# Odd chunks' differences moved from GpSimd to VectorE in the fine and final sweeps

## The chip, the cores and the metric

The kernel runs on all eight cores of one Trainium2 chip. Cores 0, 2, 4 and 6 each take one row of the batch, the others run the same program on zeros. The time is the device time in microseconds of the slowest core; smaller is better.

## The reference

For each of four batch rows (512 steps by 512 features) a first layer adds an attention-weighted block sum, projected, to the input and normalizes; a GRU then runs over the 512 steps, and its states are added to its input:

```python
x = x + _L0_cond_ref(x, 1, L0_cond_rms_weight, cond_2048, L0_cond_Wk, L0_cond_Wo, L0_cond_ln_gamma, L0_cond_ln_beta)
x = x + _L1_cond_ref(cond_2048, x, L1_cond_W_ih, L1_cond_W_hh, L1_cond_b_ih, L1_cond_b_hh)
...
def cell(h, x):
    gi = x @ W_ih + b_ih
    gh = h @ W_hh + b_hh
    i_r, i_z, i_n = jnp.split(gi, 3, axis=-1)
    h_r, h_z, h_n = jnp.split(gh, 3, axis=-1)
    r = jax.nn.sigmoid(i_r + h_r)
    z = jax.nn.sigmoid(i_z + h_z)
    n = jnp.tanh(i_n + r * h_n)
    h_new = (1.0 - z) * n + z * h
```

## The kernel before

The GRU isn't stepped. All 512 states are guessed and improved in sweeps: with the states of the sweep before as input, the gates of all steps come from matmuls, and the recurrence `h = z * h + (1 - z) * n`, linear once z and n are known, is one scan instruction along time. There are 12 sweeps: one from the input alone, five coarse (fp16 states), one "mid" that computes the products afresh with the low halves of the weights, four fine and one final. The fine and final sweeps keep the mid sweep's products as a base and add only what the change of the states since then contributes: the difference `d16 = states - at_mid` in fp16, multiplied by the fp16 weights. At the end the kernel counts how many states moved by less than a bound; only if some did not settle does a slow loop run.

A sweep has eight items, each one chunk of 128 features for one half of time (256 steps): (half, chunk) in the order (0,0) (0,1) (1,0) (1,1) (0,2) (0,3) (1,2) (1,3). Items are numbered through, 0 to 95: mid 48 to 55, fine 56 to 87, final 88 to 95. An odd item has an odd chunk. An item multiplies the four chunks of its own half; a chunk that was made three or more items earlier in the same sweep is taken from this sweep, else from the sweep before (BEHIND = 3). The chunks are multiplied in the order in which they were made, so that the newest comes last.

One fine item, engine by engine (lines of the kernel before):
- TensorE: four matmuls that load the base of the gates r and n through a unit matrix (809, 811), then for each of the four chunks a wait for its difference and three matmuls r, n, z (820): 16 matmuls of 128x256.
- ScalarE: reset gate, a sigmoid of PSUM (398, `reset_gate`); update gate and its complement (410, 411, `update_gate`); `seed`, a copy of the base of z into the PSUM bank of a later item (423); `tanh` (429). In the final sweep also `far` (440) and `squared` (450), which belong to the check of the result.
- VectorE: reset gate times product (605, `reset_product`), plus the input's part (611, `argument`), the scan (633, `recurrence`); in the final sweep the count of settled states (650, `settled`), and at the end the output sums (656).
- GpSimd: the addend (1 - z) * n (311, `addend`), the difference (321, `change`), in the mid sweep the low part of the base (303), in the final sweep the movement (333).

Each engine's order is fixed when the program is built: `steps` gives every operation the key item + lag, with one lag for each kind of sweep (coarse, mid, fine, whole), and sorts. The fine lag holds for the final sweep too. Engines execute in that order and wait for counters of what they need. GpSimd counts its differences in `d_ready`; a matmul waits for a count of it. On GpSimd the fine order is addend(k+1), difference(k), addend(k+2), ...; on VectorE product(k), argument(k), scan(k-1); on ScalarE reset(k), update(k), seed(k+2), tanh(k).

Of the kernel before, what the change touches and what calls it, by code (L numbers as in the profile page):

```python
# [21 lines left out]
ALU = mybir.AluOpType  # L22
# [11 lines left out]
N_FINE = 4  # L34
# [13 lines left out]
def cond_resid_gru(nc, x, h0, q, rms_w, wkT, woT, ln_g, ln_b, w_ih, w_hh, b_ih, b_hh, out):  # L48
# [11 lines left out]
    with ExitStack() as ctx:  # L60
# [99 lines left out]
        def y_of(n):  # L160
# [6 lines left out]
         y_ready, stats_ready, mv_ready, std_ready, rstd_ready, xg_ready, x1_ready, x1_turned, x1T_ready, starts,  # L167
         brz_ready, whh16_ready, whh_low_ready, at_mid_ready, rn_done, z_done, z_ready, seeded, grz_ready, r_ready, gi16_ready,
         base_high_ready, base_low_ready, ident16_made, rhn_ready, base_n_ready, npre_ready, n_ready,
         add_ready, h_ready, d_ready, moved_ready, sq_ready, still_ready, still_sum, still_read, flag_ready,  # L170
         out_turned, out_ready, out_stored, warm_ready, r_products, r_grz, r_rz, r_rhn, r_npre, r_n, r_add, r_new,
         r_moved, r_sq, r_still, r_h, r_sum, r_read, r_turned, r_out, r_stored) = [sem(n) for n in (
            "wk_in wo_in wih_in whh_in rows_in norm_in bias_in id_zero id_made consts sel_made q_made beta_wide gamma_wide "
# [3 lines left out]
            "std_ready rstd_ready xg_ready x1_ready x1_turned x1T_ready starts brz_ready whh16_ready "  # L177
            "whh_low_ready at_mid_ready rn_done z_done z_ready seeded grz_ready r_ready gi16_ready "
            "base_high_ready base_low_ready ident16_made rhn_ready base_n_ready npre_ready n_ready add_ready "
            "h_ready d_ready moved_ready sq_ready still_ready still_sum still_read flag_ready out_turned "  # L180
            "out_ready out_stored warm_ready r_products r_grz r_rz r_rhn r_npre r_n r_add r_new r_moved r_sq "
            "r_still r_h r_sum r_read r_turned r_out r_stored").split()]

# [10 lines left out]
        def chunk(i):  # L194
            return ORDER[i % ITEMS][1]
# [13 lines left out]
        def item_of(i, h):  # L209

            return same_sweep(i, h) - (0 if renewed(i, h) else ITEMS)
# [46 lines left out]
        def columns_read(i):  # L258

            s = seg(i)  # L260
            return slice(s.start + 1 if s.start else 0, min(s.stop + 1, T))

        def differs(i):

            return kind(i) in (MID, FINE) or kind(i) == FINAL and chunk(i) < 2

        with nc.Block() as block:
# [16 lines left out]
            @block.gpsimd  # L284
            def _(pool):
                pool.memset(ident[:], 0.0).then_inc(id_zero, 1)
                pool.wait_ge(id_zero, 1)
                pool.affine_select(out=ident[:], in_=ident[:], compare_op=ALU.not_equal, fill=1.0, base=0,
                                   pattern=[[-1, P]], channel_multiplier=1).then_inc(id_made, 1)

                def narrowed(i):

                    if kind(i) == INPUT:
                        pool.wait_ge(grz_ready, i + 1)
                        pool.tensor_copy(gi16[chunk(i)][:, :, seg(i)], gi[:, chunk(i), 0:2, seg(i)]  # L295
                                         ).then_inc(gi16_ready, 1)

                def low_part(i):

                    if kind(i) == MID:  # L300
                        c, s = chunk(i), seg(i)
                        pool.wait_ge(base_high_ready, i % ITEMS + 1)
                        pool.tensor_tensor(base_low[:, c, :, s], grz[:, i % SLOTS], base_high[:, c, :, s],
                                           ALU.subtract).then_inc(base_low_ready, 1)

                def addend(i):
                    pool.wait_ge(n_ready, i + 1)
                    pool.wait_ge(z_ready, i + 1)
                    if i >= SLOTS:
                        pool.wait_ge(h_ready, i - SLOTS + 1)  # L310
                    pool.tensor_tensor(add[:, i % SLOTS, :], zc[:, i % SLOTS, :], nt[:, i % SLOTS, :], ALU.mult  # L311
                                       ).then_inc(add_ready, 1)

                def change(i):

                    s = seg(i)
                    if differs(i):
                        pool.wait_ge(h_ready, i + 1)
                        pool.wait_ge(steps_far, 2)
                        cols = slice(s.start + 1, s.stop + 1)  # L320
                        pool.tensor_tensor(d16[(i // ITEMS + 1) % 2][:, chunk(i), cols],  # L321
                                          states_out(i)[:, chunk(i), cols], at_mid[:, chunk(i), cols], ALU.subtract
                                          ).then_inc(d_ready, 1)

                def movement(i):

                    if kind(i) == FINAL:
                        m, s = i % ITEMS, seg(i)
                        cols = slice(s.start + 1, s.stop + 1)
                        pool.wait_ge(h_ready, i + 1)  # L330
                        if m >= 2:
                            pool.wait_ge(sq_ready, m - 1)
                        pool.tensor_tensor(moved[:, m % 2, :], h_fin[:, chunk(i), cols], h_cur[:, chunk(i), cols],
                                           ALU.subtract).then_inc(moved_ready, 1)

                for i, step in steps((2.2, 2.75, 2.5, 2.5), (4.05, 3.5, 3.6, 4.2), (1.65, 2.1, 3.3, 1.6),
                                    (2.25, 3.2, 2, 1.75), (3.6, 3.7, 3.8, 3.7)):
                    (addend, change, narrowed, low_part, movement)[step](i)

            @block.scalar  # L340
            def _(act):
# [89 lines left out]
                def far(i):  # L431

                    if kind(i) == FINAL:
                        m, s = i % ITEMS, seg(i)
                        if m == 0:
                            act.wait_ge(d_ready, ITEMS * (N_FINE + 1))
                            act.wait_ge(steps_far, 2)
                        if m >= 2:
                            act.wait_ge(far_ready, m - 1)
                        act.activation(far_sq[:, m % 2, :], d16[i // ITEMS % 2][:, chunk(i), s], ACT.Square,  # L440
                                       accum_out=far_n[:, m:m + 1]).then_inc(far_ready, 1)
# [14 lines left out]
                    act.activation(whh_low_n[h // 2][:, h % 2, :], whh_diff[h % 2][:, GATE_N, :], ACT.Copy,  # L456
                                   scale=WEIGHTS_LOW).then_inc(whh_low_ready, 1)

                for i, step in steps((1, 1.3, 1.2, 1.3), (1.6, 2.15, 1.75, 1.3), (2.2, 2.65, 1.95, 2.2),
                                    (2.4, 1.85, 5.3, 2.9), (4.2, 4.55, 4.3, 3.85), (0, -0.35, -0.2, 0)):  # L460
                    (reset_gate, update_gate, tanh, far, squared, seed)[step](i)
                    if step != 2:
                        continue
                    if 3 <= i < 3 + C:
                        low_weights_scaled(i - 3)
                    if i == 0:
                        for n in range(N // SEGS, N):
                            x1_out(n)
                    elif i <= C:

                        act.wait_ge(whh_in, 16 * C)
                        act.copy(whh16[:, i - 1, :], whh_sb[:, i - 1, :]).then_inc(whh16_ready, 1)

            @block.vector
            def _(dve):
# [149 lines left out]
                def recurrence(i):  # L625
# [5 lines left out]
                    else:  # L631
# [2 lines left out]
                                           add[:, i % SLOTS, :], states[:, chunk(i), s.start:s.start + 1],  # L634
                                           ALU.mult, ALU.add).then_inc(h_ready, 1)

                def small_states(i):

                    if next_is_mid(i):
                        cols = columns_read(i)  # L640
                        dve.wait_ge(h_ready, i + 1)
                        dve.tensor_scalar(at_mid_small[:, chunk(i), cols], at_mid[:, chunk(i), cols],
                                          1.0 / WEIGHTS_LOW, None, ALU.mult).then_inc(at_mid_ready, 1)
# [12 lines left out]
                    dve.tensor_tensor(o_sb[:, n, :], x1[:, n, :], out_banks[n][:], ALU.add).then_inc(out_ready, 1)  # L656

                last = TOTAL - 1
                for i, step in steps((0.3, 1, 1.6, 1), (0.75, 1.45, 1.3, 1.3), (2.35, 3.15, 2.95, 2.3),
                                    (1.25, 1.85, 1.45, 1.8), (2.87, 3.18, 2.73, 4.35), (5, 5.35, 5, 4.4)):  # L660
                    if i == last and step in (1, 2):

                        output(step - 1)
                    (preactivations, reset_product, recurrence, argument, small_states, settled)[step](i)
                    if step == 2 and i < 2 + C:
                        if 2 <= i:
                            low_weights_made(i - 2)
                    if i == last and step == 2:
                        for n in range(N // SEGS, N):
                            output(n)  # L670
# [9 lines left out]
            def _(pe):  # L680
# [65 lines left out]
                def products(i):  # L746
# [67 lines left out]
                    for n, h in enumerate(in_order(i)):  # L814
                        if kind(i) == COARSE:
                            pe.wait_ge(h_ready, item_of(i, h) + 1)
                        else:
                            pe.wait_ge(d_ready, item_of(i, h) + 1 - ITEMS * SWEEPS.index(MID))
                        for g in (GATE_R, GATE_N, GATE_Z):
                            last = pe.matmul(places[g], whh16[:, h, columns(g)], states_of(i, h)[:, h, s],  # L820
                                             start=False, stop=(n == C - 1), skip_group_check=True)
                            if g in ends and n == C - 1:
                                last.then_inc(ends[g], 1)
# [169 lines left out]
```

## Time and profile before

| | us |
|---|---|
| median of 3 runs | 249.45 (248.80 to 249.81) |
| the profiled execution | 248.82 |
| its span on the slowest core (core 6) | 247.1 |
| mid sweep, from TensorE's side | about 141 to 161 |
| fine sweeps | about 161 to 222 |
| final sweep and end | about 222 to 247 |

| engine | busy us | share of the span |
|---|---|---|
| TensorE | 237.4 | 96% |
| VectorE | 187.0 | 76% |
| ScalarE | 171.6 | 69% |
| GpSimd | 117.4 | 48% |

Busy time is a mean over stages with different limits, so a change in one stage is read from that stage's own rows. TensorE's matmuls are pipelined, and its busy time hides short waits; those show in the weight loads and in the distance from one item's first matmul to the next. In the rows, PE is TensorE, PEld its weight loads, DVE VectorE, ACT ScalarE, POOL GpSimd.

### The profile page before, as it was taken

Reading aid. Unit: us, or ns where it says so; the run is one execution under the profiler, and the core shown is the slowest. Engines: PE = TensorE matmul, PEld = TensorE weight load, DVE = VectorE, ACT = ScalarE, POOL = GpSimd, SP = SyncE. Lnnn points to the kernel's source line nnn. Section 1 sums busy time; section 2 is a strip of 40 time slices with the busy share of each in tenths; the row PEclk is TensorE's granted clock in tenths of the full one; section 3 lists DMA queues with packets and bytes.
Section 4 is the critical chain, followed back from the end, with each engine's and each line's share of the span. In section 5 each row is a group of like instructions: output and inputs, shape, how many; then the busy total and the mean of one; then the engine's idle time right before and its main releaser. Section 6 shows DMA issues by size and latency. Waiting matters only on the chain.

```text
span 247.1 us, 5243 instructions; the slowest of 8 cores (243.3 to 247.1 us)
## 1 busy us (share of the span) xinstructions
PE 237.4 (96%) x1744; PEld 188.5 (76%) x1744; DVE 187.0 (76%) x412; ACT 171.6 (69%) x503; POOL 117.4 (48%) x170
## 2 busy tenths in 40 slices
PE   8899999999999999999999999987999999999992
PEld 3222388888888888888888888866888888888781
DVE  1144665336676999999999989877888888888885
ACT  2016042464886887777777768896888888898982
POOL 1000000231232444444444429998767777677971
PEclk9998589999999999999999999999999999999998
DMA  6999920000000000000000000000000000000013
GB/s 134 304 348 338 323 92 0 0 3 0 1 0 0 3 0 4 1 4 0 3 0 3 1 1 3 0 3 0 1 4 0 3 1 4 0 3 0 0 48 127
DMA packets 3087, 10.87 MB, mean 44 GB/s; under 512 B 738, under 2 KB 738, under 8 KB 2804
## 3 DMA queue, kind: packets, MB, share of 16 engines
q1 hardware_dynamic: 2592, 10.49, 13.1%
q8 instruction: 14, 0.23, 0.4%
q10 hardware_dynamic: 468, 0.05, 0.2%
q14 instruction: 13, 0.11, 0.1%
HBM read 9.49 MB, written 1.05 MB: 43 GB/s over the span
## 4 chain that ended last, share of the span: by engine, by line
PE 72%; DVE 13%; ACT 5%; issue 4%; DMA 3%; POOL 3%; SPq 1%; ACTq 0%; POOLq 0%; DVEq 0%
PE p_rn L820 24%; PE p_z L820 11%; PE p_rn L790 11%; PE p_z L790 6%; DMA x_sb<-x 3%; PE p_rn L811 3%; PE p_rn L809 3%; DVE p_rn L602 2%; DVE p_rn L611 2%; DVE h L633 2%; PE p_rn L686 2%; PE p_rn L802 2%; PE p_z L802 1%; PE p_z L711 1%; ACT y L394 1%
## 5 line engine op out<-in xcount | busy, mean ns | idle before, releaser
L311 POOL TENSOR_TENSOR add<-wo_sb,x_sb 128x256 f32<-128x256 f32 x96 | 69.8, 727 | 69.7 <-ACT x_sb L429 51.8
L820 PE MATMUL p_rn<-d,whh 128*128 128x256 f16 x320 | 56.0, 273 | 2.8 <-POOL d L321 2.8
L820 PE MATMUL p_rn<-h,whh 128*128 128x256 f16 x320 | 54.8, 273 | 0.0
L429 ACT ACTIVATE x_sb<-p_rn 128x256 f32<-128x256 f32 x96 | 36.7, 382 | 12.3 <-DVE p_rn L599 4.4
L820 PE MATMUL p_z<-d,whh 128*128 128x256 f16 x160 | 43.6, 272 | 0.0
L820 PE MATMUL p_z<-h,whh 128*128 128x256 f16 x160 | 43.6, 272 | 0.0
L398 ACT ACTIVATE wk_sb<-p_rn 128x256 f32<-128x256 f32 x80 | 30.7, 384 | 14.8 <-PE p_rn L820 14.3
L611 DVE TENSOR_TENSOR p_rn<-p_rn,gi 128x256 f32<-128x256 f32 x88 | 38.0, 431 | 2.8
L820 PEld LDWEIGHTS p_rn<-d,whh 128*128 128x128 f16 x320 | 29.6, 98 | 11.4 <-POOL d L321 8.1
L633 DVE TENSOR_TENSOR_SCAN h<-p_z,h,add 128x256 f16<-128x256 f32 x48 | 35.8, 745 | 0.1
L820 PEld LDWEIGHTS p_rn<-h,whh 128*128 128x128 f16 x320 | 31.0, 98 | 4.2 <-DVE h L633 0.3
L411 ACT ACTIVATE p_z<-p_z 128x256 f32<-128x256 f32 x80 | 32.0, 400 | 0.0
L633 DVE TENSOR_TENSOR_SCAN h_cur<-p_z,h_cur,add 128x256 f32<-128x256 f32 x40 | 29.7, 741 | 2.0 <-POOL add L311 2.0
L410 ACT ACTIVATE wo_sb<-p_z 128x256 f32<-128x256 f32 x80 | 30.9, 386 | 0.0
L295 POOL CAST gi_sb<-gi 128x512 f16<-128x512 f32 x8 | 4.9, 609 | 53.5 <-DVE gi L578 53.5
L790 PE MATMUL p_rn<-x1T,wih_sb 128*128 128x256 f32 x128 | 29.0, 380 | 0.0
L321 POOL TENSOR_TENSOR d<-h_cur,h 128x256 f16<-128x256 f32 x40 | 26.9, 673 | 0.6 <-DVE h_cur L633 0.4
L790 PEld LDWEIGHTS p_rn<-x1T,wih_sb 128*128 128x128 f32 x128 | 24.2, 190 | 3.4 <-issue 0.2
L605 DVE TENSOR_TENSOR p_rn<-p_rn,wk_sb 128x256 f32<-128x256 f32 x40 | 17.2, 431 | 9.7 <-ACT wk_sb L398 9.3
L602 DVE SCALAR_TENSOR_TENSOR p_rn<-p_rn,bhh_sb,wk_sb 128x256 f32<-128x256 f32 x48 | 22.6, 471 | 2.5 <-ACT y L394 2.2
L811 PE MATMUL p_rn<-wih_sb,ident 128*128 128x256 f16 x80 | 19.6, 273 | 0.0
L809 PE MATMUL p_rn<-wih_sb,ident 128*128 128x256 f16 x80 | 19.6, 272 | 0.0
(155 smaller groups left out, 392.5 us busy)
## 6 DMA issues: line engine op xcount, KB each, us to landing
wih_sb<-w_ih SPq DMA_DIRECT2D x4, 768.0 KB, 16.1
whh_sb<-w_hh SPq DMA_DIRECT2D x4, 768.0 KB, 22.6
x_sb<-x SPq DMA_DIRECT2D x4, 256.0 KB, 4.7
wk_sb<-wkT SPq DMA_DIRECT2D x1, 1024.0 KB, 9.6
wo_sb<-woT SPq DMA_DIRECT2D x1, 1024.0 KB, 12.4
out<-xb SPq DMA_DIRECT2D x4, 256.0 KB, 2.1
norm_rows<-ln_b ACTq DMA_DIRECT2D x1, 2.0 KB
norm_rows<-ln_g ACTq DMA_DIRECT2D x1, 2.0 KB
```

Of the source, the lines that this page charges most:

```text
L311: pool.tensor_tensor(add[:, i % SLOTS, :], zc[:, i % SLOTS, :], nt[:, i % SLOTS, :], ALU.mult).then_inc(add_ready, 1)
L398: act.activation(rs[:, i % SLOTS, :], products_r(i), ACT.Sigmoid).then_inc(r_ready, 1)
L410: act.activation(zc[:, i % SLOTS, :], pre, ACT.Sigmoid, scale=-1.0)
L411: act.activation(update(i), pre, ACT.Sigmoid).then_inc(z_ready, 1)
L429: act.activation(nt[:, i % SLOTS, :], products_n(i), ACT.Tanh).then_inc(n_ready, 1)
L602: dve.scalar_tensor_tensor(out=products_n(i), in0=products_n(i), scalar=b_n, in1=r, op0=ALU.add, op1=ALU.mult).then_inc(rhn_ready, 1)
L611: dve.tensor_tensor(products_n(i), products_n(i), gi[:, chunk(i), GATE_N, seg(i)], ALU.add).then_inc(npre_ready, 1)
L633: dve.tensor_tensor_scan(states[:, chunk(i), s.start + 1:s.stop + 1], update(i), add[:, i % SLOTS, :], states[:, chunk(i), s.start:s.start ...
L790: last = pe.matmul(places[g], wih_sb[:, h, columns(g)], x1T[:, h, s], start=(h == 0 and g != GATE_N), stop=(h == C - 1), skip_group_check= ...
L809: pe.matmul(places[g], ident16[:], base_high[:, c, KEPT[g], s], start=(g != GATE_N), stop=False, skip_group_check=True)
L811: pe.matmul(places[g], ident16[:], base_low[:, c, KEPT[g], s], start=False, stop=False, skip_group_check=True)
L820: last = pe.matmul(places[g], whh16[:, h, columns(g)], states_of(i, h)[:, h, s], start=False, stop=(n == C - 1), skip_group_check=True)
```

## The change

The differences of odd chunks in the fine and final sweeps are made by VectorE, with its own counter `d_vector`; those of even chunks, and all of the mid sweep, stay on GpSimd, with `d_pool`. A waiting engine waits for the counter of the engine that made the difference. The fine lags of all three engines are set anew; those of coarse, mid and input sweeps stay.

```diff
+        def on_vector(i):
+            return chunk(i) % 2 == 1 and kind(i) != MID
+
+        def d_wait(engine, i):
+            for counted, mine in ((d_pool, False), (d_vector, True)):
+                n = sum(differs(j) and on_vector(j) == mine for j in range(i + 1))
+                if on_vector(i) == mine:
+                    engine.wait_ge(counted, n)
...
-                    if differs(i):
+                    if differs(i) and not on_vector(i):
                         pool.wait_ge(h_ready, i + 1)
...
-                                          ).then_inc(d_ready, 1)
+                                          ).then_inc(d_pool, 1)
...
-                for i, step in steps((2.2, 2.75, 2.5, 2.5), (4.05, 3.5, 3.6, 4.2), (1.65, 2.1, 3.3, 1.6),
-                                    (2.25, 3.2, 2, 1.75), (3.6, 3.7, 3.8, 3.7)):
+                for i, step in steps((2.2, 2.75, 2.5, 2.5), (4.05, 3.5, 3.95, 4.2), (1.65, 2.1, 3.3, 1.6),
+                                    (2.25, 3.2, 2.5, 1.75), (3.6, 3.7, 3.8, 3.7)):
                     (addend, change, narrowed, low_part, movement)[step](i)
...
-                            act.wait_ge(d_ready, ITEMS * (N_FINE + 1))
+                            for j in (i - 1, i - 2):
+                                d_wait(act, j)
...
-                for i, step in steps((1, 1.3, 1.2, 1.3), (1.6, 2.15, 1.75, 1.3), (2.2, 2.65, 1.95, 2.2),
-                                    (2.4, 1.85, 5.3, 2.9), (4.2, 4.55, 4.3, 3.85), (0, -0.35, -0.2, 0)):
+                for i, step in steps((1, 1.3, 0.85, 1.3), (1.6, 2.15, 1.75, 1.3), (2.2, 2.65, 1.95, 2.2),
+                                    (2.4, 1.85, 6.35, 2.9), (4.2, 4.55, 4.3, 3.85), (0, -0.35, -1.2, 0)):
                     (reset_gate, update_gate, tanh, far, squared, seed)[step](i)
...
+                def change(i):
+                    s = seg(i)
+                    if differs(i) and on_vector(i):
+                        dve.wait_ge(h_ready, i + 1)
+                        cols = slice(s.start + 1, s.stop + 1)
+                        dve.tensor_tensor(d16[(i // ITEMS + 1) % 2][:, chunk(i), cols],
+                                          states_out(i)[:, chunk(i), cols], at_mid[:, chunk(i), cols], ALU.subtract
+                                          ).then_inc(d_vector, 1)
...
-                for i, step in steps((0.3, 1, 1.6, 1), (0.75, 1.45, 1.3, 1.3), (2.35, 3.15, 2.95, 2.3),
-                                    (1.25, 1.85, 1.45, 1.8), (2.87, 3.18, 2.73, 4.35), (5, 5.35, 5, 4.4)):
+                for i, step in steps((0.3, 1, 2.45, 1), (0.75, 1.45, 1.3, 1.3), (2.35, 3.15, 3.3, 2.3),
+                                    (1.25, 1.85, 1.45, 1.8), (2.87, 3.18, 4.28, 4.35), (5, 5.35, 5, 4.4),
+                                    (3, 3, 3.4, 3)):
...
-                    (preactivations, reset_product, recurrence, argument, small_states, settled)[step](i)
+                    (preactivations, reset_product, recurrence, argument, small_states, settled, change)[step](i)
...
-                            pe.wait_ge(d_ready, item_of(i, h) + 1 - ITEMS * SWEEPS.index(MID))
+                            d_wait(pe, item_of(i, h))
```

## Rows read from the trace of the kernel before

**Rows 1.** The page, part 1: busy us, share of the span, instructions.

```profile
PE 237.4 (96%) x1744; PEld 188.5 (76%) x1744; DVE 187.0 (76%) x412; ACT 171.6 (69%) x503; POOL 117.4 (48%) x170
```

**Rows 2.** Windows: length, busy PE, PEld, DVE, ACT, POOL, clock, DMA share, GB/s.

```profile
186.00:201.00 15.00, 15.00 (x134) 12.43 (x131) 12.60 (x26) 13.10 (x42) 11.26 (x17) 1.00 0.01 2
...
231.00:237.00 6.00, 5.43 (x49) 4.36 (x46) 5.26 (x15) 6.00 (x24) 5.59 (x9) 1.00 0.01 3
```

**Rows 3.** Waits of the weight loads, 171 to 232 us: total us, times, longest.

```profile
PEld p_rn L820 <- POOL d L321: 4.9, 17, 0.7
```

**Rows 4.** Timeline: first matmul of items 73, 74, 75 (start us, us, what).

```profile
194.20 0.27 PE L809 MATMUL p_rn<-wih_sb,ident 128*128 128x256 f16 x1
...
195.95 0.27 PE L809 MATMUL p_rn<-wih_sb,ident 128*128 128x256 f16 x1
...
197.84 0.27 PE L809 MATMUL p_rn<-wih_sb,ident 128*128 128x256 f16 x1
```

**Rows 5.** The same timeline: from item 72's reset gate to item 74's.

```profile
194.29 0.38 ACT L398 ACTIVATE wk_sb<-p_rn 128x256 f32<-128x256 f32 x1 [0.17 <-PE p_rn L820]
...
194.70 0.43 DVE L605 TENSOR_TENSOR p_rn<-p_rn,wk_sb 128x256 f32<-128x256 f32 x1 [0.35 <-ACT wk_sb L398]
...
195.17 0.43 DVE L611 TENSOR_TENSOR p_rn<-p_rn,gi 128x256 f32<-128x256 f32 x1
...
195.51 0.74 DVE L633 TENSOR_TENSOR_SCAN h_cur<-p_z,h_cur,add 128x256 f32<-128x256 f32 x1
195.63 0.38 ACT L429 ACTIVATE x_sb<-p_rn 128x256 f32<-128x256 f32 x1
...
196.10 0.72 POOL L311 TENSOR_TENSOR add<-wo_sb,x_sb 128x256 f32<-128x256 f32 x1 [0.54 <-ACT x_sb L429]
...
196.78 0.67 POOL L321 TENSOR_TENSOR d<-h_cur,h 128x256 f16<-128x256 f32 x1
...
197.50 0.11 PEld L820 LDWEIGHTS p_rn<-d,whh 128*128 128x128 f16 x2 [0.25 <-POOL d L321]
...
197.94 0.38 ACT L398 ACTIVATE wk_sb<-p_rn 128x256 f32<-128x256 f32 x1 [0.17 <-PE p_rn L820]
```

**Rows 6.** The chain that ended last: first and last of 16 late matmul pairs.

```profile
171.92 0.39 PE p_rn L820 x2
...
226.77 0.39 PE p_rn L820 x2
```

**Rows 7.** Groups of instructions: busy us, mean ns, idle before.

```profile
L621 DVE TENSOR_TENSOR h_cur<-whh_sb,whh 128x512 f32<-128x512 f32 x6 | 3.7, 679 | 0.0
```

**Rows 8.** Timeline at the start of the fine sweeps, ScalarE, GpSimd, VectorE.

```profile
163.91 0.38 ACT L398 ACTIVATE wk_sb<-p_rn 128x256 f32<-128x256 f32 x1
164.17 0.39 ACT L429 ACTIVATE x_sb<-p_rn 128x256 f32<-128x256 f32 x1
...
165.29 0.73 POOL L311 TENSOR_TENSOR add<-wo_sb,x_sb 128x256 f32<-128x256 f32 x1
...
166.05 0.75 DVE L633 TENSOR_TENSOR_SCAN h_cur<-p_z,h_cur,add 128x256 f32<-128x256 f32 x1 [0.84 <-POOL add L311]
166.72 0.41 DVE L605 TENSOR_TENSOR p_rn<-p_rn,wk_sb 128x256 f32<-128x256 f32 x1
```

**Rows 9.** Timeline of TensorE: item 60's last chunk.

```profile
171.92 0.39 PE L820 MATMUL p_rn<-d,whh 128*128 128x256 f16 x2 [0.43 <-POOL d L321]
```

**Rows 10.** Timeline of the weight loads: items 92 and 94, last chunk.

```profile
230.50 0.11 PEld L820 LDWEIGHTS p_rn<-d,whh 128*128 128x128 f16 x2 [0.35 <-POOL d L321]
...
234.64 0.11 PEld L820 LDWEIGHTS p_rn<-d,whh 128*128 128x128 f16 x2 [0.75 <-POOL d L321]
```

**Rows 11.** Groups: the settled count of the final sweep.

```profile
L650 DVE TENSOR_SCALAR_CACHE_REDUCE x1T<-x1T 128x256 f32<-128x256 f32 x8 | 3.1, 401 | 0.2 <-ACT x1T L450 0.2
```

**Rows 12.** Timeline of the input sweep: GpSimd's cast, VectorE's first three-part difference.

```profile
57.97 0.61 POOL L295 CAST gi_sb<-gi 128x512 f16<-128x512 f32 x1 [2.61 <-DVE gi L578]
...
58.48 1.87 DVE L621 TENSOR_TENSOR h_cur<-whh_sb,whh 128x512 f32<-128x512 f32 x3
```

More of the change, by code:

```diff
@@ L169, in cond_resid_gru @@
          base_high_ready, base_low_ready, ident16_made, rhn_ready, base_n_ready, npre_ready, n_ready,
-         add_ready, h_ready, d_ready, moved_ready, sq_ready, still_ready, still_sum, still_read, flag_ready,
+         add_ready, h_ready, d_pool, d_vector, moved_ready, sq_ready, still_ready, still_sum, still_read, flag_ready,
          out_turned, out_ready, out_stored, warm_ready, r_products, r_grz, r_rz, r_rhn, r_npre, r_n, r_add, r_new,
@@ L179, in cond_resid_gru @@
             "base_high_ready base_low_ready ident16_made rhn_ready base_n_ready npre_ready n_ready add_ready "
-            "h_ready d_ready moved_ready sq_ready still_ready still_sum still_read flag_ready out_turned "
+            "h_ready d_pool d_vector moved_ready sq_ready still_ready still_sum still_read flag_ready out_turned "
             "out_ready out_stored warm_ready r_products r_grz r_rz r_rhn r_npre r_n r_add r_new r_moved r_sq "
```

## The prediction

> **What bounds the kernel now.** I read the page's engine table first: TensorE is busy for 96% of the span [rows 1]. A busy matmul is no proof of a full pipe, so the second view is the windows: in the fine sweeps (186 to 201 us) TensorE counts as busy all the time, but of 15.00 us the weight loads fill only 12.43, VectorE 12.60, ScalarE 13.10 and GpSimd 11.26, with a granted clock of 1.00, the upper of the two levels [rows 2]. Third come the waits inside the fine and final sweeps: the weight load of line 820 waits 17 times, 4.9 us in all, for GpSimd's difference of line 321 [rows 3]. That is the stall that the change goes for.
>
> The timeline of one pair of items shows where it sits. Item 73 takes 195.95 - 194.20 = 1.75 us from its first matmul to that of item 74; item 74 takes 197.84 - 195.95 = 1.89 [rows 4]. So an unstalled pair would take about 3.51, and a pair as it is takes 3.657: the chain of waits has 16 such late loads, from 171.92 (item 60) to 226.77 (item 90), and 54.85 / 15 = 3.657 [rows 6]. The load that is 0.25 us late costs only 0.147 per pair, since a load normally starts some 0.1 before its matmul.
>
> The loop that makes 3.65 can be read off row by row in the same pair [rows 5]: reset gate of item 72 on ScalarE 194.29, its product on VectorE 194.70 (0.41), its argument 195.17 (0.47), its tanh 195.63 (0.46), its addend on GpSimd 196.10 (0.47), then, behind that addend in GpSimd's order, the difference of item 71 at 196.78 (0.68), the load of item 74 at 197.50 (0.72), the reset gate of item 74 at 197.94 (0.44). Sum 3.65. Item 74 needs item 71's state three items later; that state was scanned at 195.51 and was ready at 196.25, half a microsecond before GpSimd turned to it. The late item is always an even one and waits for an odd chunk; an even chunk is first read one item (1.75 us) later.
>
> **Part 1: odd differences on VectorE.** Working the sort keys of the new lags out, VectorE's order becomes scan(k-2), product(k), [difference(k-2) if odd], argument(k): the difference slips between product and argument, the scans keep their place. ScalarE's becomes reset(k+1), tanh(k), update(k+1), seed(k+4): the reset gate now goes ahead of the previous item's tanh. GpSimd keeps all addends and the even differences where they were.
> The cost of the difference on VectorE is not in the trace as such. Nearest rows: the 128x256 sum of line 611, one input in PSUM, lasts 0.43 [rows 5], the 128x512 f32-minus-f16 difference of line 621, both inputs in SBUF but twice as long, 0.679 [rows 7], the 128x256 settled count 0.401 [rows 11]. I take 0.42, bounds 0.40 and 0.68. Its follower starts after some 0.34 (195.17 to 195.51 [rows 5]).
>
> New loop, from the reset gate of an even item e at time R, each step from a row: tanh(e-1) behind it 0.26 (163.91 to 164.17); its addend 0.47 (195.63 to 196.10); the scan of e-1 0.76 after the addend's start (165.29 to 166.05); product(e+1) 0.67 after the scan's start (166.05 to 166.72) [rows 5, 8]. That is 2.16, just when its reset gate is ready too (R + 1.75 + 0.41). Difference(e-1) 0.34 later, R + 2.50; done R + 2.92; load of item e+2 0.05 later (GpSimd's difference ended at 197.45, the load came at 197.50), R + 2.97; next reset gate 0.44 on: 3.41. This is under the 3.51 that TensorE needs, so TensorE would set the pace with some 0.1 per pair to spare. VectorE then has 12.60 / 15.00 x 3.657 = 3.07 [rows 2], plus 0.34, of 3.51: near full, but below it.
> Behind the difference on VectorE stand argument(e+1) and scan(e); the argument moves by 0.34 + 0.34 - 0.47 = 0.21, hidden because its tanh now waits for the next reset gate (R + 3.77) anyway. Were that cover gone it would cost those 0.21 per pair. The seeds come one item earlier and wait for a scan that ended some 0.5 before: nothing. The new waits of ScalarE's first distance check are met long before. No DMA and nothing of SP's queue moves.
>
> **Part 2: the sum**, against the profiled execution (248.82 us, span 247.1; the median shown is 249.45, 0.63 above).
> Fine pairs, items 60 to 90: 15 x 0.147 = 2.2 gained.
> Item 60, the first that reads a fine difference late, waits 0.43 for it [rows 9]. The loop above fits there too: 0.4 gained. The mid sweep's differences stay on GpSimd, so its earlier stalls stay.
> Final sweep: items 92 and 94 wait 0.35 and 0.75 at their loads [rows 10], which less 0.1 each is 0.9. ScalarE is full there (6.00 of 6.00 [rows 2]), so I take 0.6.
> End: the settled counts now stand ahead of the scans; one lasts 0.40, its follower starting some 0.3 after [rows 11]. Two of them come ahead of the last scans (0.6); part returns, as one less stands behind the outputs. I take 0.5 lost, bounds 0 and 1.0.
> Sum: 2.2 + 0.4 + 0.6 - 0.5 = 2.7 off the profiled execution, to 246.1; off the median, 249.45 - 2.7 = 246.7. Its own range: 245.5 (no end loss, all of the final stall) to 248.0.
>
> **Rival A, slower: the two differences' engines get in each other's way.** The product is read from PSUM, the scan too; the difference is the only VectorE instruction of these sweeps with both inputs in SBUF. By the loop, it starts R' + 0.75 (0.41 + 0.34) after the reset gate R' of item e+1, and GpSimd's addend of item e starts at R' + 0.26 + 0.47 = R' + 0.73: the two start within 0.02 us of each other in every pair. If GpSimd is first and VectorE must wait for it, the difference starts one addend pitch (0.68, 196.10 to 196.78 [rows 5]) later, at R' + 1.41, its load at R' + 1.88 instead of the R' + 1.21 that an unstalled item wants, less the 0.1 of lead: 0.57 lost per pair instead of 0.147, so 15 x 0.42 = 6.3 plus the end's 0.5, less the 0.6 that may still come in the final sweep: 255.6. If only the reading part of the addend blocks (taken as 0.5), it is 0.24 per pair and 253. If VectorE is first, the addend is late by some 0.3, which the scan's wait for its argument takes up, and the forecast holds. The case decides on who starts first, by hundredths. What the trace has on it: the difference of line 621 began at 58.48, while GpSimd's cast (57.97 to 58.58) was ending, without a visible delay [rows 12]. A tenth of overlap at a cast's very end speaks weakly against blocking; no other instruction pair of this kind overlaps.
> The Trainium skill ("SBUF — State Buffer", Who interferes with whom) says that a VectorE instruction with two SBUF inputs and a GpSimd instruction that reads SBUF exclude each other for a whole instruction, the first to start keeping the port. No run here shows it yet; by that rule the result would be that of this rival or the forecast, by who is first.
>
> **Rival B, no change:** the engines share rather than exclude (difference up to 0.7), or the reset gate ahead of tanh makes the loop 0.15 longer than I add up, past the 0.1 to spare. Half of the fine gain goes, the end's loss stays: 248.3 to 250.5, say 249.3. For it: VectorE and ScalarE would both be over 90% busy. Against: the loop's steps are all taken from rows.
>
> **Rival C: the change does less than it says,** as the late load then waits for something else (an even difference, a seed). An even difference ends at R' + 0.4 and is wanted 1.3 after; seeds are wanted two items later. This gives what B gives and is counted there.
>
> **How the numbers follow.** Forecast 0.44; rival A in its strengths, 251 to 256, 0.42; rival B with C 0.14. The likeliest is the forecast, 246.7, by itself 245.5 to 248.0. Both signs are nearly as likely, so the 8-in-10 range reaches from 245.5 to 255.6, leaving out the worst of A and a gain beyond the sum. About 0.5% is what a measurement of this kernel can tell from no change; faster by more 0.44, within it 0.14, slower by more 0.42.
>
> **What would show it.** Right: pairs of 3.5 us in the fine sweeps, no wait of the load for a difference, VectorE's difference near 0.42, the last scans some 0.5 later against TensorE's last item. Rival A: differences of 0.7 to 1.1 us, or a gap ahead of them with their inputs long there, beside an addend of GpSimd, and pairs near 4 us. Rival B: pairs of 3.6 with an unblocked difference and waits moved to VectorE's or ScalarE's order. The forecast is wrong if a pair takes over 3.66.

## The result, and the profile after

| | us |
|---|---|
| before, median of 6 runs | 249.26 |
| after, median of 6 runs | 253.72 |
| ratio after / before, with its 95% interval | 1.0176 [1.0148, 1.0205] |
| the profiled execution of after | 253.66, span 251.9 on core 0 |

Now and then an execution falls into a slower state with a lower granted clock on one die (278.58 after, 0.87 to 0.89 on cores 0 to 3), and the ratio and its interval leave such runs out.

The changed kernel is slower by 1.8%. The forecast was 246.7; what happened is rival A. The time lies inside the range, on the other side of no change than the forecast.

The page's engine table after the change, busy us and share of the span, against [rows 1]:

```profile
PE 237.9 (94%) x1744; PEld 188.7 (75%) x1744; DVE 198.6 (79%) x430; ACT 168.4 (67%) x503; POOL 106.6 (42%) x152
```

VectorE gained 18 instructions (430 for 412) and GpSimd lost 18 (152 for 170): the differences moved as the change says. But VectorE's busy time grew by 198.6 - 187.0 = 11.6 us, where 18 differences of the predicted 0.42 would add at most 7.6. The windows, with the columns of [rows 2], show the middle of the fine sweeps and the final one:

```profile
186.00:201.00 15.00, 13.78 (x122) 11.34 (x121) 14.32 (x28) 11.27 (x39) 7.41 (x12) 1.00 0.01 2
...
231.00:237.00 6.00, 5.69 (x52) 4.79 (x52) 5.75 (x15) 4.85 (x17) 4.49 (x8) 1.00 0.00 0
```

In the first, weight loads fell from 12.43 to 11.34 us and VectorE rose from 12.60 to 14.32, at a granted clock of 1.00 in both kernels: TensorE waits more, and not for its clock. Whom it waits for stands in the waits, 171 to 235 us, against [rows 3]:

```profile
PEld p_rn L842 <- DVE d L654: 8.8, 15, 0.6
```

Where 17 loads waited 4.9 us for GpSimd's difference, 15 now wait 8.8 us for VectorE's. The timeline of the weight loads shows them one by one; here stand those of items 60, 64 and 90, against [rows 6]:

```profile
172.13 0.11 PEld L842 LDWEIGHTS p_rn<-d,whh 128*128 128x128 f16 x2 [0.58 <-DVE d L654]
...
179.62 0.11 PEld L842 LDWEIGHTS p_rn<-d,whh 128*128 128x128 f16 x2 [0.58 <-DVE d L654]
...
231.40 0.11 PEld L842 LDWEIGHTS p_rn<-d,whh 128*128 128x128 f16 x2 [0.59 <-DVE d L654]
```

Still every even item but one, and 0.58 late instead of 0.25. From 179.62 to 231.40 there are 13 pairs of items in 51.78 us: 3.983 each, against 3.657 before. From item 60 to item 90 it is 231.40 - 172.13 = 59.27 us instead of 54.85, a loss of 4.4, which is nearly all of the 4.8 by which the two profiled spans differ (251.9 - 247.1).

What the differences cost is in the view of the tile d by line (count: shortest, median and longest in ns, first and last start):

```profile
L654 DVE TENSOR_TENSOR d<-h_cur,h x16: 416/984/990, 171.2 to 230.4; 128x256 f16<-128x256 f32 x16
L654 DVE TENSOR_TENSOR d<-h_fin,h x2: 552/725/898, 234.3 to 238.3; 128x256 f16<-128x256 f32 x2
```

One of the 16 lasts 0.416, the size that was predicted; the median is 0.984, with the same shape and the same inputs. The short one stands in the second of the 16 rounds, the only one of them in which VectorE starts first, by 0.07; there it is GpSimd's addend that lasts longer, 0.94 for its usual 0.73:

```profile
175.07 0.42 DVE L654 TENSOR_TENSOR d<-h_cur,h 128x256 f16<-128x256 f32 x1
...
175.14 0.94 POOL L321 TENSOR_TENSOR add<-wo_sb,x_sb 128x256 f32<-128x256 f32 x1 [0.48 <-ACT x_sb L439]
```

What lies beside a long one is in the timeline of one pair, against [rows 5]:

```profile
192.00 0.38 ACT L408 ACTIVATE wk_sb<-p_rn 128x256 f32<-128x256 f32 x1 [0.74 <-PE p_rn L842]
...
193.75 0.39 ACT L408 ACTIVATE wk_sb<-p_rn 128x256 f32<-128x256 f32 x1 [0.26 <-PE p_rn L842]
194.03 0.38 ACT L439 ACTIVATE x_sb<-p_rn 128x256 f32<-128x256 f32 x1
194.17 0.43 DVE L616 TENSOR_TENSOR p_rn<-p_rn,wk_sb 128x256 f32<-128x256 f32 x1
...
194.49 0.73 POOL L321 TENSOR_TENSOR add<-wo_sb,x_sb 128x256 f32<-128x256 f32 x1 [0.39 <-ACT x_sb L439]
194.51 0.98 DVE L654 TENSOR_TENSOR d<-h_cur,h 128x256 f16<-128x256 f32 x1
...
195.42 0.42 DVE L622 TENSOR_TENSOR p_rn<-p_rn,gi 128x256 f32<-128x256 f32 x1
195.54 0.11 PEld L842 LDWEIGHTS p_rn<-d,whh 128*128 128x128 f16 x2 [0.58 <-DVE d L654]
...
195.98 0.38 ACT L408 ACTIVATE wk_sb<-p_rn 128x256 f32<-128x256 f32 x1 [0.74 <-PE p_rn L842]
```

GpSimd's addend starts at 194.49, VectorE's difference at 194.51. The addend takes its usual 0.73; the difference takes 0.98, and its follower starts 0.91 after it instead of some 0.34. The loop of a pair closes through it: reset gate of the even item 192.00, reset gate of the odd one 1.75 later, difference 0.76 after that, 0.98 for it, 0.05 to the load, 0.44 to the next even reset gate: 3.98.

### The profile page after: what moved, and what is told of

It reads as the page before. It is cut to its first block, busy times and chain, and to the rows that moved or that the text cites. A ratio compares the mean times of both kernels' runs of the same rounds, so it can differ in the third digit from the quotient of the medians.

```text
span 251.9 us, 5225 instructions; the slowest of 8 cores (250.0 to 251.9 us)
## 1 busy us (share of the span) xinstructions
PE 237.9 (94%) x1744; PEld 188.7 (75%) x1744; DVE 198.6 (79%) x430; ACT 168.4 (67%) x503; POOL 106.6 (42%) x152
## 4 chain that ended last, share of the span: by engine, by line
PE 55%; DVE 21%; issue 9%; ACT 6%; POOL 4%; DMA 3%; SPq 0%; POOLq 0%; ACTq 0%; DVEq 0%
PE p_rn L842 16%; PE p_rn L812 11%; PE p_z L842 7%; PE p_z L812 5%; POOL add L321 4%; DVE h_cur L644 3%; DVE d L654 3%; DMA x_sb<-x 3%; DVE p_rn L613 2%; DVE p_rn L622 2%; DVE p_rn L616 2%; DVE h L644 2%; DVE h_fin L644 2%; PE p_rn L708 2%; PE p_z L824 1%
## 5 line engine op out<-in xcount | busy, mean ns | idle before, releaser
L842 PEld LDWEIGHTS p_z<-h,whh 128*128 128x128 f16 x160 | 15.6, 97 | 1.9
L842 PEld LDWEIGHTS p_z<-d,whh 128*128 128x128 f16 x160 | 15.6, 97 | 1.9
```

## The experiments

All are made from the changed kernel. **The theory**, called the port theory, is rival A: the difference, VectorE's only instruction here with both inputs in SBUF, is held by the addend of GpSimd that starts 0.02 us before it. **The first rival**, the order theory: it is the new orders that cost the time, above all the reset gate ahead of the previous tanh; the long difference is only how that shows. **The second**: the long duration belongs to the instruction, whatever runs beside it.

**Orders alone.** All differences go back to GpSimd, under the changed kernel's orders.

```diff
-            return chunk(i) % 2 == 1 and kind(i) != MID
+            return False
```

> All orders of the changed kernel, but every difference stays on GpSimd (the odd ones in the place that their key gives them, behind the next addend). Port theory (VectorE's difference waits while GpSimd reads SBUF): no difference on VectorE, so none that lasts 0.98; but the addend of an even item now starts 0.73 after the reset gate of the item behind it, and the odd difference behind it starts 0.69 later and ends at 2.09, load at 2.14 where 1.21 is wanted: 0.83 lost per pair, pairs near 4.3 us, 258 to 261 us. Order theory (the reset gate ahead of tanh alone makes the loss): as the changed kernel, pairs of 3.9 to 4.0, 253 to 254.

Measured: 261.86 beside 249.60 for the kernel before, ratio 1.0515 [1.0458, 1.0571]. One pair, timelines of ScalarE, GpSimd and the weight loads:

```profile
193.13 0.11 PEld L842 LDWEIGHTS p_rn<-d,whh 128*128 128x128 f16 x2 [0.93 <-POOL d L331]
...
193.56 0.38 ACT L408 ACTIVATE wk_sb<-p_rn 128x256 f32<-128x256 f32 x1 [1.08 <-PE p_rn L842]
...
195.31 0.38 ACT L408 ACTIVATE wk_sb<-p_rn 128x256 f32<-128x256 f32 x1 [0.26 <-PE p_rn L842]
...
196.05 0.73 POOL L321 TENSOR_TENSOR add<-wo_sb,x_sb 128x256 f32<-128x256 f32 x1 [0.39 <-ACT x_sb L439]
...
196.74 0.67 POOL L331 TENSOR_TENSOR d<-h_cur,h 128x256 f16<-128x256 f32 x1
...
197.46 0.11 PEld L842 LDWEIGHTS p_rn<-d,whh 128*128 128x128 f16 x2 [0.93 <-POOL d L331]
```

A pair takes 197.46 - 193.13 = 4.33: 0.43 to the even reset gate, 1.75 to the odd one (the tanh of the even item now stands behind it), 0.74 to the addend, 0.69 to the difference behind that, 0.72 to the load. The order theory as it stood (pairs of 3.9 to 4.0) missed, and the port theory's pairs near 4.3 came, with a time 0.9 above the 258 to 261 that it gave. So the new orders do cost 0.67 per pair while GpSimd makes the differences, and moving the odd ones to VectorE, held as they are, takes 0.35 of that away. This run alone doesn't decide between theory and rival, since it has no VectorE difference; it shows that the new orders without the move cost time.

**The move alone.** Odd differences on VectorE, all three engines with the lags of the kernel before (in the diff GpSimd, ScalarE, VectorE).

```diff
-    for i, step in steps((2.2, 2.75, 2.5, 2.5), (4.05, 3.5, 3.95, 4.2), (1.65, 2.1, 3.3, 1.6),
-    (2.25, 3.2, 2.5, 1.75), (3.6, 3.7, 3.8, 3.7)):
+    for i, step in steps((2.2, 2.75, 2.5, 2.5), (4.05, 3.5, 3.6, 4.2), (1.65, 2.1, 3.3, 1.6),
+    (2.25, 3.2, 2, 1.75), (3.6, 3.7, 3.8, 3.7)):
...
-    for i, step in steps((1, 1.3, 0.85, 1.3), (1.6, 2.15, 1.75, 1.3), (2.2, 2.65, 1.95, 2.2),
-    (2.4, 1.85, 6.35, 2.9), (4.2, 4.55, 4.3, 3.85), (0, -0.35, -1.2, 0)):
+    for i, step in steps((1, 1.3, 1.2, 1.3), (1.6, 2.15, 1.75, 1.3), (2.2, 2.65, 1.95, 2.2),
+    (2.4, 1.85, 5.3, 2.9), (4.2, 4.55, 4.3, 3.85), (0, -0.35, -0.2, 0)):
...
-    for i, step in steps((0.3, 1, 2.45, 1), (0.75, 1.45, 1.3, 1.3), (2.35, 3.15, 3.3, 2.3),
-    (1.25, 1.85, 1.45, 1.8), (2.87, 3.18, 4.28, 4.35), (5, 5.35, 5, 4.4),
+    for i, step in steps((0.3, 1, 1.6, 1), (0.75, 1.45, 1.3, 1.3), (2.35, 3.15, 2.95, 2.3),
+    (1.25, 1.85, 1.45, 1.8), (2.87, 3.18, 2.73, 4.35), (5, 5.35, 5, 4.4),
```

> The odd differences on VectorE, behind the next product, with all other orders of the kernel before. In those orders GpSimd's addend starts 1.81 after an even reset gate, so its reading is over (0.6 later, 2.4) when the difference starts at 2.50. Port theory: difference 0.42, load at 2.97 as wanted; the argument behind it makes tanh end 0.07 past the next reset gate; pairs of 3.51 to 3.60, 246.5 to 248. Order theory: the same or the time of the kernel before, difference 0.42. Theory that VectorE's difference is slow by itself (types, or reading what the scan has just written): difference 0.98, load 0.56 late, pairs near 3.97, 253 to 254.

Measured: 247.05, ratio 0.9908 [0.9881, 0.9935]. The tile d by line:

```profile
L654 DVE TENSOR_TENSOR d<-h_cur,h x16: 415/416/441, 171.3 to 223.8; 128x256 f16<-128x256 f32 x16
```

and the timeline of one pair in the fine sweeps, then of the final sweep:

```profile
195.14 0.73 POOL L321 TENSOR_TENSOR add<-wo_sb,x_sb 128x256 f32<-128x256 f32 x1 [0.26 <-ACT x_sb L439]
...
195.76 0.42 DVE L654 TENSOR_TENSOR d<-h_cur,h 128x256 f16<-128x256 f32 x1
196.10 0.43 DVE L622 TENSOR_TENSOR p_rn<-p_rn,gi 128x256 f32<-128x256 f32 x1
...
227.04 0.73 POOL L321 TENSOR_TENSOR add<-wo_sb,x_sb 128x256 f32<-128x256 f32 x1
...
227.29 0.76 DVE L654 TENSOR_TENSOR d<-h_fin,h 128x256 f16<-128x256 f32 x1
...
228.11 0.11 PEld L842 LDWEIGHTS p_rn<-d,whh 128*128 128x128 f16 x2 [0.36 <-DVE d L654]
```

The second rival falls: the last 13 of the 16 differences of the fine sweeps come when the addend has been running for 0.59 to 0.63, and last 0.41 to 0.42; the first three come at 0.57 and last 0.43 to 0.44. In the final sweep, 0.25 after an addend's start, the same instruction lasts 0.76. These two and the changed kernel's give one size for the hold. Subtract the 0.42 of work from each held difference's end: 194.51 + 0.98 - 0.42 = 195.07, which is 0.58 after its addend's start; 227.29 + 0.76 - 0.42 = 227.63, 0.59 after. A difference that comes at 0.62 isn't held, and one that comes at 0.57 is held by 0.02. So of the addend's 0.73 us some 0.6 keep VectorE out.

**The same orders as the change, difference ahead of the product.** One lag: the difference stands directly behind its scan.

```diff
-                                    (3, 3, 3.4, 3)):
+                                    (3, 3, 3.3, 3)):
```

> The changed kernel with one lag changed (3.4 to 3.3): the odd difference comes straight behind its scan, ahead of the product. It then starts 0.52 after the reset gate, 0.2 ahead of GpSimd's addend (0.73) instead of 0.02 behind it. Port theory: difference 0.42, the addend waits or lasts some 0.1 to 0.3 longer, no late loads, pairs of 3.51, 246 to 247.5. Order theory: still 3.9 to 4.0, 253 to 254. Slow by itself: 0.98, load at 1.55 for 1.21, pairs of 3.75, 250 to 251.

Measured: 247.07, ratio 0.9901 [0.9866, 0.9935]. Timeline:

```profile
196.38 0.43 DVE L654 TENSOR_TENSOR d<-h_cur,h 128x256 f16<-128x256 f32 x1
...
196.59 0.81 POOL L321 TENSOR_TENSOR add<-wo_sb,x_sb 128x256 f32<-128x256 f32 x1 [0.39 <-ACT x_sb L439]
```

The difference now starts 0.21 ahead of the addend. It lasts 0.43, and it is the addend that grows, from 0.73 to 0.81. This speaks against the first rival: ScalarE's and GpSimd's orders are those of the changed kernel, and some 6.6 us are gone by moving one instruction past another on VectorE. Moving it changes more than the overlap, though, so the next two leave the place of the difference alone.

**One input from PSUM.** Same orders, same place; the difference's second operand is the r product of a later item, in PSUM. This kernel leaves out the subtraction of the mid states, so its states are not the reference's, and only its times count.

```diff
-states_out(i)[:, chunk(i), cols], at_mid[:, chunk(i), cols], ALU.subtract
+states_out(i)[:, chunk(i), cols], products_r(i + 2), ALU.subtract
...
-FAR = 2.0 ** -12
+FAR = 2.0 ** 60
-SETTLED = 2.0 ** -17
+SETTLED = 2.0 ** 40
```

> The changed kernel, order and start times unchanged, but VectorE's difference subtracts a PSUM operand (the r products of the item whose product it has just made) in place of the mid states in SBUF: one SBUF input instead of two. The states come out otherwise than the reference's, and the bounds of the settling check are widened so that the slow loop stays out. Port theory: starts beside the addend as before, lasts 0.42, pairs of 3.51 to 3.55, 246 to 247.5. Order theory and slow by itself: 0.98 or a wait elsewhere, pairs near 3.98, 253 to 254.

Measured: 245.92, ratio 0.9859 [0.9817, 0.99]. The tile d by line:

```profile
L654 DVE TENSOR_TENSOR d<-h_cur,p_rn x16: 410/411/415, 171.1 to 223.6; 128x256 f16<-128x256 f32 x16
```

and the timeline of one pair:

```profile
195.51 0.73 POOL L321 TENSOR_TENSOR add<-wo_sb,x_sb 128x256 f32<-128x256 f32 x1 [0.39 <-ACT x_sb L439]
195.53 0.41 DVE L654 TENSOR_TENSOR d<-h_cur,p_rn 128x256 f16<-128x256 f32 x1
```

The two start 0.02 apart as in the changed kernel, with the addend first; neither holds the other. Orders, place and start times are those of the changed kernel, so the first rival falls, and it is the second SBUF input that makes the hold.

**The addend a little later.** Same orders and operands; one small instruction ahead of the addends of even chunks, so that GpSimd has more to do and loses the race.

```diff
+                    if kind(i) in (FINE, FINAL) and chunk(i) % 2 == 0:
+                        pool.memset(spare[:], 0.0)
```

> The changed kernel with one thing added: ahead of the addend of every even item of the fine and final sweeps, behind its waits, GpSimd sets a single column to zero, so that this addend starts some hundredths to two tenths of a microsecond later (the length of that instruction isn't in a trace yet; estimate 0.1). More work for GpSimd, nothing else moved. Port theory, first to start keeps it: VectorE's difference is now ahead, lasts 0.42, the addend behind it is prolonged by some 0.2, pairs near 3.5, 247 to 248. If the delay is under 0.02 the addend is still first and nothing changes. Theory that both share the port, or that GpSimd always goes first: difference still 0.7 to 1.0, pairs 3.9 or more, 253 to 255.

Measured: 247.13 beside 249.43, ratio 0.9873 [0.9844, 0.9902]. Timeline:

```profile
196.19 0.10 POOL L323 MEMSET spare<- 128x1 f32 x1 [0.37 <-ACT x_sb L442]
196.22 0.41 DVE L657 TENSOR_TENSOR d<-h_cur,h 128x256 f16<-128x256 f32 x1
196.24 0.99 POOL L324 TENSOR_TENSOR add<-wo_sb,x_sb 128x256 f32<-128x256 f32 x1
...
196.56 0.42 DVE L625 TENSOR_TENSOR p_rn<-p_rn,gi 128x256 f32<-128x256 f32 x1
...
197.26 0.75 DVE L647 TENSOR_TENSOR_SCAN h_cur<-p_z,h_cur,add 128x256 f32<-128x256 f32 x1 [0.28 <-POOL add L324]
```

The start order is turned round, by 0.02 the other way, and with it who is held: the difference lasts 0.41, the addend 0.99. So it is in 15 of the 16 rounds; in the first, the difference comes 0.17 behind its addend and lasts 0.84. The scan then waits 0.28 for the addend, which costs TensorE nothing here: pairs take 3.50. This kernel takes 6.6 us less than the changed one, by work added.

**Old orders with the change's early seeds.** The move alone left some waits in the final sweep; would the change's seed and distance lags help there? Against the move alone:

```diff
-    (2.4, 1.85, 5.3, 2.9), (4.2, 4.55, 4.3, 3.85), (0, -0.35, -0.2, 0)):
+    (2.4, 1.85, 6.35, 2.9), (4.2, 4.55, 4.3, 3.85), (0, -0.35, -1.2, 0)):
```

> The orders of the kernel before with odd differences on VectorE behind the next product (the 247.05 version), and from the changed kernel only ScalarE's earlier seeds and later distance checks. The fine pairs stay at 3.50. In the final sweep two distance checks move from items 92 and 93 to the end and seeds end one item earlier, so item 94's late difference (0.53 in the other) starts 0.3 to 0.5 earlier: 246.3 to 247.0, at most 0.5 better; no gain would mean that the end is set by the last scans and output sums alone.

> The same kernel as the first run with the old orders and odd differences on VectorE, again beside the version with early seeds, for five rounds: 247.0 within 0.5, 0.8 to 1.2% faster than the kernel before.

Measured: 247.64, ratio 0.9929 [0.9911, 0.9947], beside the move alone, run again, at 247.36, ratio 0.9912 [0.9889, 0.9934]. The second run of the move alone came as expected; the early seeds bring no gain that can be seen, where 246.3 to 247.0 was hoped for. The timeline of the end shows why, with early seeds:

```profile
242.38 0.40 ACT L451 ACTIVATE far_sq<-d 128x256 f32<-128x256 f16 x1
...
242.78 0.40 ACT L451 ACTIVATE far_sq<-d 128x256 f32<-128x256 f16 x1
...
243.18 0.40 ACT L451 ACTIVATE far_sq<-d 128x256 f32<-128x256 f16 x1
243.49 0.19 ACT L451 ACTIVATION_READ_ACCUMULATOR far_sq<-d 128x1 f32 x1
243.70 0.17 DVE L694 TENSOR_SCALAR still_n<-far_n 128x8 f32<-128x8 f32 x1 [0.77 <-ACT far_sq L451]
```

and in the second run of the move alone:

```profile
242.82 0.40 ACT L451 ACTIVATE far_sq<-d 128x256 f32<-128x256 f16 x1
243.12 0.19 ACT L451 ACTIVATION_READ_ACCUMULATOR far_sq<-d 128x1 f32 x1
243.34 0.17 DVE L694 TENSOR_SCALAR still_n<-far_n 128x8 f32<-128x8 f32 x1
```

Three distance checks instead of one now stand at the end of ScalarE's order, and VectorE's last count waits 0.77 for them: the work taken out of the final sweep comes back behind it. So the end here is set by the distance checks, and not, as the expectation had it for this case, by the last scans and output sums alone.

The move alone, the difference ahead of the product, and the later addend all compute the same as the kernel before and are faster than it by 0.9 to 1.3%, and than the changed kernel by some 2.6%; their intervals overlap, so none of the three is shown to be the best. In all three the two odd differences of the final sweep are still held in part (0.44 to 0.93). Not tried: a mixture of them, and what the final sweep's remaining waits could still give.

## Why the prediction was wrong

**The step that failed** is the first of part 1: "The cost of the difference on VectorE ... I take 0.42, bounds 0.40 and 0.68", and with it "done R + 2.92". It took 0.98, outside the bounds. The rows from which it was sized ([rows 5, 7, 11]) give the work rightly: 0.41 to 0.43 wherever GpSimd did not start first. What they couldn't give is the time it is held, 0.57 us, which depends on what GpSimd does at that moment.

**The place was seen, the side was not.** Rival A had both starts: addend R' + 0.73, difference R' + 0.75. Measured from the odd reset gate at 193.75 they are 0.74 and 0.76. The text says that hundredths decide, and its own sum gave GpSimd the lead by 0.02, as it came in 14 of the 16 rounds; still the rival got 0.42 against 0.44. What held it down was [rows 12], a difference that began without delay as a cast of GpSimd was ending. That row could say little: the difference came 0.51 into a cast of 0.61, in its last sixth, and an addend of 0.73 no longer holds in its last fifth, after 0.59. How long a cast holds is not measured.

**The Trainium skill** ("SBUF — State Buffer", Who interferes with whom) gave this result as a rule: with two SBUF inputs VectorE contends with a GpSimd instruction that reads SBUF, and the order of issue decides who is blocked. The traces agree with both parts, with 0.98 for 0.42 in one order and 0.99 for 0.73 in the other, and with 0.41 when one input is in PSUM. That the first holds the other "for a whole instruction", as the prediction put it and the same page has it in its section on SBUF's two separate sides, is more than they show: 0.58 of the addend's 0.73, and 0.28 of the difference's 0.42. Here the measurement decides.

**Rival A's price.** Whole blocking was put at 0.57 lost per pair (255.6 in all), a reading part of 0.5 at 0.147 + 0.24, some 0.39 (253). Measured: 3.983 - 3.51 = 0.47, between the two, for a hold of 0.57. The first two pairs behind item 60 lost less, as one difference there (0.416) was not held, so item 60 to 90 cost 4.4, not the full 15 x 0.33 = 4.9.

**The loop** held in its other steps: the difference starts 194.51 - 192.00 = 2.51 after the even reset gate, predicted 2.50. Without the hold the loop through the difference is 1.75 + 0.76 + 0.41 + 0.05 + 0.44 = 3.41, the predicted 3.41, and the four kernels whose fine differences run unheld, all or nearly all, run pairs of 3.50, TensorE's own pace, predicted 3.51. So it was right that the late load bounds the fine sweeps, and that it goes if the difference comes in time.

**The other terms.** Item 60: 0.4 gained was predicted, the wait of its matmul [rows 9]. That matmul still waits 0.31 instead of 0.43, so 0.1 came, since its difference is held too (0.84). With the PSUM operand the matmul's wait is gone, and its load waits 0.16 instead of 0.58. Final sweep: 0.6 predicted, 0.06 came. From the first load of item 91 to that of item 95 it was 234.88 - 226.98 = 7.90 us before, 239.47 - 231.63 = 7.84 after, and 231.55 - 224.36 = 7.19 with the PSUM operand: 0.7 was there to be had and the hold, which lengthens both odd differences there (0.55 and 0.90 for 0.41), took most of it. End: 0.5 lost was predicted. From the first load of item 95 to the load of the check's matmul it is 245.21 - 234.88 = 10.33 before and 250.01 - 239.47 = 10.54 after: 0.2, inside the bounds. The earlier seeds and the 0.21 by which the argument moves: no wait for a seed is among the late loads of after, and in [rows 5]'s counterpart above the argument is done 0.14 before the next reset gate (195.98), even with the hold ahead of it.

**The sum without the hold.** The kernel with the PSUM operand has the change's orders and its count of instructions, and its profiled execution took 245.79 where the forecast's sum said 246.1. Its median lies 249.60 - 245.92 = 3.7 below the kernel before, where the sum said 2.7, and the interval of its ratio takes in both. This bears out the other terms together; it is no version of the change, as its second operand is another.

**Rival B** falls. VectorE at 14.32 of 15.00 looks like an engine that has become the bound, but 0.57 of each difference is waiting that counts as busy; without the hold the same orders run at 3.50, with VectorE busy for 14.10 of 15.00 us and TensorE for all of them.

## What to carry to other kernels

Before an elementwise instruction is moved from GpSimd to VectorE, count its SBUF inputs, and where it has two, work out from the rows what GpSimd starts around that moment; a duration from a quiet stretch is only its lower bound. If two starts hang on the same earlier instruction (here the odd reset gate, 0.74 and 0.76 before them), they meet in the same way round after round (here in 14 of 16), so a tie of hundredths is not a mishap that averages out but a cost on each. Then choose the order on purpose: let the instruction that the critical loop needs start first, by its place on its engine or by a little work ahead of the other.

## What the runs showed that was not expected

**How long each holds the other.** GpSimd's 128x256 fp32 addend (0.73) keeps VectorE's difference out until 0.58 to 0.59 after its start (two rows above; differences that come at 0.62 are not held). The other way round, the difference (0.42) keeps the addend out until 0.28 to 0.29 after its own start: 196.24 + 0.99 - 0.73 = 196.50 is 0.28 after 196.22, and 196.59 + 0.81 - 0.73 = 196.67 is 0.29 after 196.38. The short difference of the changed kernel gives the same: 175.14 + 0.94 - 0.73 = 175.35 is 0.28 after 175.07. That is one way in which VectorE first is the cheaper order: 0.26 is lost instead of 0.57, and here on an engine with time to spare.

**A held instruction looks busy.** The profile shows the hold as a longer duration, not as a wait; no view names GpSimd as the releaser. It is found by comparing the shortest and the median duration of one line (416 and 984 ns) and looking at what runs beside the long ones.

**The order of two starts 0.02 us apart is worth 6.6 us.** With a tenth of a microsecond of work added to GpSimd ahead of each even addend the changed kernel went from 253.7 to 247.1.
